# A DLRM tower: transposes and layer 1 set between the table look-ups, row numbers held in PSUM, and smaller rings

### Which function is being tuned?

```python
e = jnp.stack([tbl_f[ids[:, f]] for f in range(26)], axis=1)      # 2048 x 26 x 128
all_vecs = jnp.concatenate([dense_proj[:, None, :], e], axis=1)    # 27 vectors a row
interactions = jnp.einsum('bnd,bmd->bnm', all_vecs, all_vecs)
rows, cols = np.triu_indices(27, k=1)
z = jnp.concatenate([dense_proj, interactions[:, rows, cols]], axis=1)
h = jnp.concatenate([z, dense_proj], axis=1)                       # 607 columns
h = jnp.maximum(h @ W_top1 + b_top1, 0.0)                          # 512
h = jnp.maximum(h @ W_top2 + b_top2, 0.0)                          # 256
y = h @ W_top3
```

### What was edited?

Five things change together.

- TensorE's order: a turn's first look-up is done at the end of the turn before, and the others alternate with the first tile's transposes and with layer 1 of the turn before. The second tile's transposes stand between the halves of the products. ScalarE and VectorE follow the same order, and the use of the three PSUM banks is counted over the whole program.
- The selections are made by `tensor_tensor` with both sides broadcast, half a table at a time (4 or 5 steps of 256, thus 1024 or 1280 elements a partition), from row numbers that lie in a PSUM bank, into a ring of four places. Before, one `tensor_scalar` made one step of both tables (512 elements) into a ring of eight.
- Layer 1 has one bank for both halves of its outputs instead of two; the bank saved holds the row numbers.
- The rows that GpSimd gathers have two buffers instead of three, and the dense input has one instead of two.
- In the first turn the last pair of tables is gathered (18 tables) and not looked up; those tables are loaded after the weights.

```diff
-    RING = 3
+    RING = 2
...
-    SELECT_RING = 8
+    SELECT_RING = 4
...
+    LATE = N_TURNS_WITHOUT_LAST
+    assert NGT % G4 == 0 and 0 < LATE < TURNS - 1
+
+    def looked_up_in(turn):
+
+        return range(MG - 1 if turn < LATE else MG)
+
+    def groups_in(turn):
+
+        return [range(g * G4, (g + 1) * G4) for g in range(NGT // G4)] + [range(NGT, NGT + 2)] * (turn < LATE)
...
-        h1_ps = pb("h1_ps", [P, C1, UB])
+
+        h1_ps = pb("h1_ps", [P, 2, UB])
+        row_ps = pb("row_ps", [P, 512])
...
+        USERS = [("M", 0, 0)]
+        for turn in range(TURNS):
+            n = len(groups_in(turn))
+            USERS += [("M", turn, 1)] + [("X", turn, -1)] * (turn > 0)
+            for k in range(n):
+                USERS += [("T", turn, k)] + [("M", turn, 2 + k)] * (2 + k in looked_up_in(turn))
+            if turn < TURNS - 1:
+                USERS += [("T", turn, k) for k in range(n, 2 * n)] + [("M", turn + 1, 0), ("X", turn, 0)]
+            else:
+                USERS += [("X", turn, 0)] + [("T", turn, k) for k in range(n, 2 * n)] + [("X", turn, 1)]
...
             def table_to_low(m):
                 source = matrix_tables[m].rearrange("(k c) d -> k c d", k=KV)
@@ -285,9 +309,13 @@
             table_to_low(2)
             table_to_low(3)
             ids_to_ring(0, 2)
-            dense_to_ring(0)
-            for m in range(4, NMT):
-                table_to_low(m)
+            table_to_low(4)
+            table_to_low(5)
+            ids_to_ring(0, 3)
+            table_to_low(6)
+            table_to_low(7)
+            dense_in_place(0)
+            ids_to_ring(1, 0)
             sp.dma_start(w1d[:, :], w1_dense[:, :]).then_inc(weights_in, 16)
             sp.dma_start(w1e[:, :], w1_again[:, :]).then_inc(weights_in, 16)
             w1_source = w1_pairs.rearrange("(c k) n -> k c n", k=K1)
@@ -295,14 +323,14 @@
                 sp.dma_start(w1p[lo:hi, :, :], w1_source[lo:hi, :, :]).then_inc(weights_in, 16)
             sp.dma_start(w2s[:, :, :], w2.rearrange("(c k) n -> k c n", k=P)).then_inc(weights_in, 16)
             sp.dma_start(cols[:, :], columns[:, :]).then_inc(weights_in, 16)
-            dense_to_ring(1)
-            for g in range(IDS_RING, MG):
-                ids_to_ring(0, g)
+            for m in range(8, NMT):
+                table_to_low(m)
             for turn in range(1, TURNS):
...
                 r = tile % RING
-                for g in range(NG):
+                for g, group in enumerate(groups_in(tile // U)):
                     if tile >= RING:
-                        pool.wait_ge(vec_made, (tile - RING) * NG + g + 1)
-                    for v in groups[g]:
-                        at = tile * NGT + v
+                        t, u = divmod(tile - RING, U)
+                        pool.wait_ge(vec_made, groups_before(t) + u * len(groups_in(t)) + g + 1)
+                    for v in group:
+                        at = index_at(tile, v)
                         nc.gpsimd.indirect_dma_start(
                             out=rows[r][:, v * D:(v + 1) * D], out_offset=None, in_=gather_tables[v][:, :],
                             in_offset=bass.IndirectOffsetOnAxis(ap=index[:, at:at + 1], axis=0),
...
-                    step = step_of(turn, group, c)
-                    if c % AT_ONCE == 0:
-                        pe.wait_ge(selected, step + AT_ONCE)
-                    for i in range(2):
-                        m = 2 * group + i
-                        half = out[:, i * UB:(i + 1) * UB]
-                        chosen = select[:, step % SELECT_RING, i, :]
+                out = bank_of("M", turn, group)
+                for i in range(2):
+                    m = 2 * group + i
+                    half = out[:, i * UB:(i + 1) * UB]
+                    for c in range(STEPS[group]):
+                        part, at = divmod(c, STEPS[group] // 2)
+                        n = made_by(turn, group, i, part)
+                        if at == 0:
+                            pe.wait_ge(selected, n + 1)
+                        chosen = select[:, n % SELECT_RING, at, :]
                         nc.tensor.matmul(half, table_hi[m][:, c, :], chosen, start=c == 0 and i == 0, stop=False,
                                          skip_group_check=True)
                         last = nc.tensor.matmul(half, table_lo[m][:, c, :], chosen, start=False,
                                                 stop=c == STEPS[group] - 1, skip_group_check=True)
-                    if c % AT_ONCE == AT_ONCE - 1:
-                        last.then_inc(select_used, AT_ONCE)
-
-            def tile_vectors(turn, u):
+                        if at == STEPS[group] // 2 - 1:
+                            last.then_inc(select_used, 1)
...
+            def transpose_group(turn, k):
+
+                u, g = divmod(k, len(groups_in(turn)))
                 tile = turn * U + u
                 r = tile % RING
-                for g in range(NG):
-                    pe.wait_ge(gathered[r][g], (tile // RING + 1) * (16 * len(groups[g])))
-                    mine = ("T", u * NG + g)
-                    wait_bank(pe, turn, mine)
-                    for k, v in enumerate(groups[g]):
-                        last = nc.tensor.transpose(vec_ps[bank_of(turn, mine)][:, k * P:(k + 1) * P],
-                                                   rows[r][:, v * D:(v + 1) * D], ident[:, :])
-                    last.then_inc(vec_made, 1)
...
                     pe.wait_ge(dense_low, turn + 1)
-                if turn > 0:
-                    pe.wait_ge(h1_high, (turn - 1) * BANKS1 + bank + 1)
-                    pe.wait_ge(h1_low, (turn - 1) * BANKS1 + bank + 1)
+                if turn > 0 or bank > 0:
+                    pe.wait_ge(h1_high, turn * BANKS1 + bank)
+                    pe.wait_ge(h1_low, turn * BANKS1 + bank)
                 for o in (2 * bank, 2 * bank + 1):
                     rows_o = slice(o * P, (o + 1) * P)
...
             def look_ups(turn):
-                for group in range(MG):
-                    look_up(turn, group)
-                    if group == 1 and turn > 0:
-                        tile_pairs(turn, ("XB", 1), turn * U - 1)
+
+                look_up(turn, 1)
+                if turn > 0:
+                    tile_pairs(turn, -1)
+                for k in range(len(groups_in(turn))):
+                    transpose_group(turn, k)
+                    if turn > 0 and k == 2:
+                        layer1(turn - 1, 0)
+                    if 2 + k in looked_up_in(turn) and k < 2:
+                        look_up(turn, 2 + k)
+                    if k == 2 and MG - 1 in looked_up_in(turn):
+                        look_up(turn, MG - 1)
 
 
 
             pe.wait_ge(ident_ready, 1)
             pe.wait_ge(gram_cleared, 1)
+            look_up(0, 0)
             look_ups(0)
-            for u in range(U):
-                tile_vectors(0, u)
-                tile_gram(0, u, 0)
-                tile_gram(0, u, 1)
-            tile_pairs(0, ("X", 0), 0)
-            pe.wait_ge(weights_hi, 3)
-            pe.wait_ge(weights_lo, 3)
+            n = len(groups_in(0))
+            gram(0, 0, 0)
+            transpose_group(0, n)
+            transpose_group(0, n + 1)
+            gram(0, 0, 1)
+            for k in range(n + 2, 2 * n):
+                transpose_group(0, k)
+            look_up(1, 0)
+            gram(0, 1, 0)
+            gram(0, 1, 1)
+            tile_pairs(0, 0)
             pe.wait_ge(ones_ready, 2)
             for turn in range(1, TURNS - 1):
+                if turn == 1:
+                    pe.wait_ge(weights_hi, 3)
+                    pe.wait_ge(weights_lo, 3)
                 look_ups(turn)
-                tile_vectors(turn, 0)
-                tile_gram(turn, 0, 0)
-                layer1_dense(turn - 1, 0)
-                layer1_pairs(turn - 1, 0)
-                tile_gram(turn, 0, 1)
-                layer1_dense(turn - 1, 1)
-                layer1_pairs(turn - 1, 1)
-                tile_vectors(turn, 1)
-                tile_gram(turn, 1, 0)
+                layer1(turn - 1, 1)
+                n = len(groups_in(turn))
+                gram(turn, 0, 0)
+                transpose_group(turn, n)
+                transpose_group(turn, n + 1)
+                gram(turn, 0, 1)
+                for k in range(n + 2, 2 * n):
+                    transpose_group(turn, k)
+                look_up(turn + 1, 0)
+                gram(turn, 1, 0)
                 layer2(turn - 1)
-                tile_gram(turn, 1, 1)
-                tile_pairs(turn, ("X", 0), turn * U)
+                gram(turn, 1, 1)
+                tile_pairs(turn, 0)
                 layer3(turn - 1)
 
             turn = TURNS - 1
...
-            def make_selection(turn, group):
-                n = turn * MG + group
-                dve.wait_ge(ids_in[n % IDS_RING], (n // IDS_RING + 1) * 32)
-                numbers = row_nof[KINDS.index(STEPS[group])]
```

(148 more changed lines are left out.)

241 lines of the change are left out of this document (113 added, 128 removed).

### What does the profiler show before the change?

The page is one execution under the profiler, slowest core; times in us unless marked ns, Lnnn a source line. Parts: engine busy times, 40 slices in busy tenths (PEclk is TensorE's granted clock), DMA queues, the critical chain, the costliest instruction groups (busy, mean ns, idle before and its releaser), DMA issues.

```text
span 419.7 us, 14189 instructions
## 1 busy us (share of the span) xinstructions
PE 351.5 (84%) x6416; PEld 325.1 (77%) x6416; DVE 234.3 (56%) x463; ACT 114.8 (27%) x188; POOL 275.8 (66%) x264
## 2 busy tenths in 40 slices
PE   0761487898899998998899889997899889998857
PEld 0761485798779887997889887996889887998656
DVE  5780573994339821992369533980379533952221
ACT  2352034223322303313231332221232332221302
POOL 6887797777777777777777777777777777000000
PEclk9986599999999999999999999998999999999979
DMA  6999532243123422344224422433224322000000
GB/s 190 267 270 234 141 70 68 50 128 100 53 60 100 104 75 59 82 104 98 53 53 125 114 53 58 109 93 78 59 56 126 104 52 61 27 0 3 3 2 0
DMA packets 18149, 36.53 MB, mean 87 GB/s; under 512 B 5462, under 2 KB 7134, under 8 KB 18090
## 3 DMA queue, kind: packets, MB, share of 16 engines
q1 hardware_dynamic: 9882, 18.83, 17.0%
q0 software_dynamic: 8192, 16.79, 15.7%
q10 hardware_dynamic: 16, 0.01, 0.0%
HBM read 35.60 MB, written 0.01 MB: 85 GB/s over the span
## 4 chain that ended last, share of the span: by engine, by line
PE 73%; ACT 11%; SPq 7%; issue 4%; DMA 3%; DVE 1%; ACTq 0%
PE vec_ps L344 19%; PE vec_ps L346 19%; PE gram_ps L374 13%; ACT vecs L540 8%; PE h_ps L389 7%; PE h_ps L390 6%; PE h_ps L391 6%; DMA ids<-ids_matrix 3%; SPq L295 2%; SPq L278 2%; PE h_ps L433 2%; PE vec_ps L383 2%; SPq L297 2%; ACT vecs L523 2%; ACT h_hi L549 1%
## 5 line engine op out<-in xcount | busy, mean ns | idle before, releaser
L323 POOL DMA_INDIRECT rows<-tbl,index x256 | 274.9, 1074 | 79.2 <-issue 76.5
L344 PE MATMUL vec_ps<-select,table_hi 125*128 125x256 f32 x704 | 173.8, 288 | 31.8 <-DVE select L644 19.2
L346 PE MATMUL vec_ps<-select,table_lo 125*128 125x256 f32 x704 | 171.8, 286 | 1.0 <-issue 1.0
L644 DVE TENSOR_SCALAR select<-ids,row_nof 125x512 fp32r<-125x512 int32 x352 | 153.4, 498 | 22.0 <-DMA ids<-ids_matrix 18.5
L344 PEld LDWEIGHTS vec_ps<-select,table_hi 125*128 125x128 f32 x704 | 137.4, 195 | 36.1 <-issue 36.1
L346 PEld LDWEIGHTS vec_ps<-select,table_lo 125*128 125x128 f32 x704 | 137.5, 195 | 0.0
L374 PE MATMUL gram_ps<-vecs 128*27 128x27 f32 x4096 | 54.3, 193 | 22.6 <-ACT vecs L540 14.2
L374 PEld LDWEIGHTS gram_ps<-vecs 128*27 128x27 f32 x4096 | 44.5, 104 | 34.4 <-ACT vecs L540 18.0
L523 ACT COPY vecs<-vec_ps 128x512 f32<-128x512 f32 x40 | 32.6, 816 | 139.5 <-PE vec_ps L346 139.5
L662 DVE SCALAR_TENSOR_TENSOR h_lo<-h_ps,h_hi 128x512 fp32r<-128x512 f32 x16 | 11.1, 692 | 76.4 <-ACT h_hi L549 65.3
L695 DVE STREAM_TRANSPOSE gram_b<-gram_ps 128x864 f32<-128x864 f32 x16 | 17.3, 1082 | 53.7 <-PE gram_ps L374 53.7
(11 more groups left out here) (47 smaller groups left out, 246.2 us busy)
## 6 DMA issues: line engine op xcount, KB each, us to landing
ids<-ids_matrix SPq DMA_DIRECT2D x40, 240.0 KB
rows<-tbl,index POOLq DMA_INDIRECT x256
table_raw<-tbl SPq DMA_DIRECT2D x6, 480.0 KB
table_raw<-tbl SPq DMA_DIRECT2D x4, 600.0 KB
dense_t<-dense_by_dim SPq DMA_DIRECT2D x8, 128.0 KB, 3.3
w1p<-w_pairs SPq DMA_DIRECT2D x1, 672.0 KB
ids<-ids_matrix SPq DMA_DIRECT2D x40, 10.0 KB
w2s<-w SPq DMA_DIRECT2D x1, 512.0 KB
```

The lines of the kernel that those rows point to most:

```text
L323: nc.gpsimd.indirect_dma_start(out=rows[r][:, v * D:(v + 1) * D], out_offset=None, in_=gather_tables[v][:, :], in_offset=bass.IndirectOffs ...
L344: nc.tensor.matmul(half, table_hi[m][:, c, :], chosen, start=c == 0 and i == 0, stop=False, skip_group_check=True)
L346: last = nc.tensor.matmul(half, table_lo[m][:, c, :], chosen, start=False, stop=c == STEPS[group] - 1, skip_group_check=True)
L644: nc.vector.tensor_scalar(select[:, step % SELECT_RING, :, :], ids[n % IDS_RING][:, :, :], numbers[:, c:c + 1], None, ALU.is_equal).then_i ...
```

### What were the times without the change?

| | |
|---|---|
| time, median of 3 runs | 426.29 us (422.91 to 428.16) |
| the profiled execution: time, span | 422.28 us, 419.7 us |
| TensorE busy, of the span | 351.5 us, 84% |
| VectorE busy | 234.3 us, 56% |
| ScalarE busy | 114.8 us, 27% |
| GpSimd busy | 275.8 us, 66% |
| mean granted TensorE clock | 0.963 |
| chain that ended last | TensorE 73%, ScalarE 11%, SyncE's queue 7%, issue 4%, DMA 3% |

### What happened to the run time?

The kernel now needs 5.0% less time.

The median went from 427.05 us (4 runs, 422.91 to 428.16) to 405.31 us (4 runs, 402.8 to 406.18): ratio 0.9498, 95% interval 0.9419 to 0.9577. The profiled execution took 406.0 us with a span of 404.2 us; the one of before, at 422.28 us, was among the fastest of its kind, so the two traces differ by 15.5 us of span where the medians differ by 21.7. Ratios here leave out those runs of either kernel that a lower granted clock had made longer.

What follows compares the result with a forecast made beforehand. The prediction took TensorE to bound the kernel where the change acts. From 426.3 us it took 29, 12 in the first turn and 17 in seven turns, to about 397 us, 8 times in 10 between 384 and 413.

Steps and rivals of the forecast that it cites:

- The first turn: End of the first turn: 64 us instead of 76.5, 12 us gained by less loading and fewer splits without the last pair.
- the gathers set the first turn's new end: First turn: without the last pair of tables, GpSimd's gathers decide when it ends, at 64 us.
- the 52 us for 36 gathers: First turn: GpSimd begins 42 gathers in 60 us, so 36 take about 52; other work adds some 12.
- The turn: Seven turns: ScalarE's copies are hidden by look-ups and layer 1 between the groups; 2.4 us off each, 17 us.
- most of TensorE's idle time: TensorE's waiting, 3.1 us in a turn, goes; about 1.8 of it is the wait for ScalarE's last copies.
- The last turn: End of the kernel: no term of its own, counted among the seven turns at 2.4 us off each.
- A place for selections: VectorE's selections: a place of 1024 elements would take about 1.0 us.
- strongest way to a slower kernel: Selections cost 30% more, 6.6 us a turn, all seen by TensorE: about 443 us; chance of any slower kernel 0.06.
- The 21.9 us: VectorE's selections in a turn: 44 steps of 512 elements at 498 ns.
- four places were enough and two row buffers too: Rings: small new waits from four places; two row buffers suffice, 41 us for 32 gathers under a 43.7 us turn.
- Selections with row numbers in PSUM: VectorE: two broadcast operands, one in PSUM, considered only as a possible cost of 30% more, 6.6 us a turn.

### Why the prediction held in its size and missed in several steps

The kernel was predicted at 397 us in a range of 384 to 413, faster by 29 us; it took 405.3, faster by 21.7.

**The main cause.** The first turn ends earlier. At the first layer 3 the new kernel is 9.6 us ahead and has done a look-up of 3.8 us more, 13.4 us in all; of what follows, five turns gain 9.0 us and the last gives back 6.9. Two things make the 13.4 us. The first is the order of the loads. Before, the ids of the first turn's last two table pairs were issued behind the weights, VectorE waited 14.4 us for them, and TensorE up to 15.0 us for the selections. Moving those two loads ahead of the weights in the old kernel, with nothing else but the first dense input moved behind them, took it from 427.3 to 414.0 us, 13.3 of the 21.7 us, and brought its first layer 3 forward by 8.9 us. The second is the pair of tables that the first turn no longer looks up: with it looked up again in the new kernel, its loads ahead of the weights, the first layer 3 begins 7.0 us later (119.45 us, not 112.45). The whole kernel is then only 3.4 us slower (408.75), because its last turn went 6.0 us better. The two overlap, as 8.9 and 7.0 are more than 13.4.

**The first turn: right size, half of the reason.** The prediction gained 12 us there, by less loading and fewer splits without the last pair. That is the second part; the wait for the ids, the somewhat larger one, it did not see. That the gathers set the first turn's new end was right: the last rows of its second tile land at 53.2 us and TensorE goes on from there. But the 52 us for 36 gathers came near by luck. The prediction took 42 gathers in 60 us for the old pace, and 8 of these 42 GpSimd instructions prepare constants; 34 gathers had begun, one of which took 9.32 us. At that pace 36 would have needed over 60 us. The new kernel's gathers are quicker, and have ended after 51.0 us.

**The turn: right mechanism, term too large.** The prediction took 2.4 us off each turn, to 43.7, since ScalarE's copies are hidden between look-ups. A turn went from 46.3 to 44.5 us, 1.8 us less, as much as the wait for ScalarE that the old profile names (14.2 us over 8 turns); that wait fell to 2.3 us in all. In the five turns between the first layer 3 and that of turn 6 it fell from 8.9 to 0 us, the gaps before the products rose from 1.6 to 5.7 us, and TensorE was busy 3 us less, in part because the granted clock fell once in them before (0.97 from 260 to 310 us) and not after. That the sum comes out at the one wait is in part chance. The prediction had taken most of TensorE's idle time, 3.1 us a turn, as a wait that the order removes. The rest is small gaps that the profile puts down to no engine, and those in front of the products grew, from 4.9 us in the old kernel to 13.3 in the new one. With the old selections in the new order a turn takes 44.35 us, with them in the old order 46.4: the order makes the gain.

**The last turn: not thought of.** The prediction gave it the same 2.4 us. From the start of layer 3 in turn 6 to the last start of layer 3 it takes 66.3 instead of 63.2 us, with 3.8 us less to do: 6.9 us lost. Gaps before the products are longer (the chain, from the second tile's products on; after, then before):

```profile
374.01 0.99 PE gram_ps L406 x64
375.01 2.26 issue
377.27 0.42 PE gram_ps L406 x29
377.69 0.31 PE h_ps L422
378.58 0.87 PE gram_ps L406 x63
379.45 1.75 issue
```

```profile
396.24 1.26 PE gram_ps L374 x80
397.50 0.33 PE h_ps L389
...
399.12 0.53 PE gram_ps L374 x43
399.66 0.80 issue
400.45 0.90 PE gram_ps L374 x59
```

VectorE's picking of 2.4 us is waited for twice instead of once (4.1 us, not 2.5); layer 1's second half waits 1.6 us for ScalarE and VectorE to empty its only bank; the gaps before the products are 4.9 us and were 0.8; and TensorE, after a stretch of 14.3 us in which it was busy for 5.8, works longer at the lower of its two clock levels, 0.50 of full speed (windows: us; PE, PEld, DVE, ACT, POOL; granted clock; after, then before):

```profile
386.40:396.30 9.90, 8.30 (x37) 8.07 (x38) 0.69 (x1) 0.60 (x1) 0.00 (x0) 0.50 0.01 2
```

```profile
406.00:411.00 5.00, 5.00 (x24) 5.00 (x25) 0.11 (x1) 0.60 (x1) 0.00 (x0) 0.53 0.00 0
```

Moving layer 2 and the pairs in the last turn, so that the picking is waited for once, made this stretch 1.5 us shorter and the kernel no faster (406.1 us). The version that looks up all pairs has the same order at its end, with the same waits for the picking and the bank, and takes 34.2 us from the last turn's first products to the last layer 3, the changed kernel 39.9: its gaps before the products are 1.4 us, not 4.9, and the clock is low for 6.8 us, not 13.7. So the gaps are the largest part of the loss, then the picking and the bank with 1.6 us each; what the clock cost by itself was not tried.

**VectorE and the rings.** A place for selections was estimated at 1.0 us and takes 1.21. The prediction's strongest way to a slower kernel was that these cost 30% more, 6.6 us a turn, and that TensorE sees all of it. The first half came true: by VectorE's busy time a turn's selections went from 19.2 to 25.1 us, 31% more. (The 21.9 us that the prediction gives for them adds up 44 records that overlap.) The second half did not: TensorE waits 6.2 us for selections in the whole kernel, because the new order puts transposes and layer 1 between the look-ups. In the old order the same selections make the turn 49.4 us and the kernel 438.4 us, slower than before the change. So neither the order nor the selections can be judged alone. That four places were enough and two row buffers too was right; with three places and three buffers it is 419.6 us. Which of the two costs that was not separated, and the waits for selections account for 3.4 us of it.

**Selections with row numbers in PSUM: missed altogether.** The prediction saw only a price in the new selections. They let the gathers run: 963 instead of 1074 ns each. With the old selections in the new kernel it is 1053 ns, TensorE waits 7.8 us for rows in the first turn, and the kernel takes 410.85 instead of 405.3 us.

In the traces the terms add up: 13.4 at the start, 9.0 in five turns, 6.9 given back, 15.5 us of span. The further 6.2 us between the medians are for the most part the old kernel's spread: its traced execution was 4.8 us under its median.

### What carries over to other kernels?

Before giving a new start-up to less work, look at the queue's order: a small load behind large ones that are needed later can be worth as much as the rest of a change. From idle time take as gain only the waits that the profile puts down to what the change removes (1.8 us a turn here, not 3.1). Before a pace is read from an engine's count of instructions, look at which of them are of the kind that is meant (34 gathers here, not 42). Where one engine makes operands for another, spread the consumer's work so that the maker keeps up: with the same selections a turn takes 49.4 us in the old order and 44.5 in the new one.

### What was not expected of the hardware?

GpSimd's gathers are held up while VectorE makes selections out of SBUF alone. Behind the first 70 us of the old kernel's trace, the 84 gathers that ran for over half of their time beside selections took 1133 ns on average, the 72 beside an idle VectorE 944 ns; in the new kernel, which compares by another operation and with the row numbers in PSUM, it is 944 ns either way (118 and 44 gathers). Once, in the first turn of the old kernel, a gather took 9.32 us (start us, us, engine, line; GpSimd, then VectorE):

```profile
50.16 1.18 POOL L323 DMA_INDIRECT rows<-tbl,index  x1 [0.30 <-issue]
51.64 9.32 POOL L323 DMA_INDIRECT rows<-tbl,index  x1 [0.30 <-issue]
```

```profile
50.84 2.88 DVE L633 TENSOR_TENSOR table_lo<-table_raw,table_hi 125x1280 fp32r<-125x1280 f32 x2
53.64 6.81 DVE L644 TENSOR_SCALAR select<-ids,row_nof 125x512 fp32r<-125x512 int32 x17
```

It began beside the splits and ended with the 17 selections behind them, against a median of 0.945 us. It is the only one: no other of the 256 took over 2.6 us, though the same runs of selections come in every turn, so what held this one for so long stays open. In the new kernel the longest gather took 1.77 us. The Trainium skill, "SBUF — State Buffer", section "SBUF: two separate sides", says that VectorE and GpSimd share one pair of SBUF ports under an exclusive lock, held for a whole instruction, and that DMAs issued by GpSimd need it for their descriptors. The trace agrees in that the gathers take longer beside selections from SBUF, on average by 0.19 us. The Trainium skill, "VectorE: DVE Perf Modes", section "Mode 2×_2P", says that a tensor_scalar from SBUF can use both read ports and that an operand in PSUM rules it out. The trace fits it in that 512 elements took a median of 481 ns and 1024 of the PSUM form 1217 ns, and in that the gathers are quick only with the latter.

In front of the products, runs of very short instructions, stand gaps of up to 2.6 us in which nothing that the profile shows is waited for: 4.9 us in all before, 13.3 after, and between 10.6 and 18.3 in the other versions of the changed kernel. The times in the traces point to one cause. TensorE has 17 such gaps in the new kernel's trace, those before other instructions included, and every one ends 1.23 to 1.54 us after a 16 KB packet has ended on the DMA queue that carries instructions (50 such packets, 1.07 us each); only about 6 in 100 moments of the trace lie 1.2 to 1.6 us behind one. In the old kernel's trace all 12 end 1.20 to 1.68 us behind one. The two of the last turn that end at 377.27 and 381.20 us follow packets of 374.93 to 375.89 and of 378.59 to 379.80 us. So TensorE most likely stands there for its next instructions, and a gap's length depends on where in the program a packet falls, which every edit shifts. This is read from the times; no run moved a packet.
